# A decoder layer of 16 tiles: from one repeated step to an instruction order written out per engine

## What was changed

The `step` functions and their 22 steps are gone. Each engine's block calls the same stages, once for every tile, in a list written out in full: one list for each engine, of its own order. No instruction, buffer or wait is added or taken away (`wait` drops a wait for a count of zero, and where the count is never zero the code now calls `wait_ge` itself). In the middle the lists follow the old order up to swaps of neighbours that differ from tile to tile; at the start and the end more is moved. The core of the diff, TensorE's and VectorE's lists at both ends:

```diff
-def run_steps(step):
-
-    for s in range(STEPS):
-        step(lambda d: Tile(s - d) if 0 <= s - d < TILES else None)
+T = [Tile(t) for t in range(TILES)]
...
             def project_q(k):
-                wait(pe, ld_xT[k.slot], 16 * (k.pair + 1))
+                pe.wait_ge(ld_xT[k.slot], 16 * (k.pair + 1))
                 wait(pe, v_blocks, k.t)
...
-            def step(at):
-                on(at(1), project_kv)
-                on(at(3), project_out)
-                on(at(2), shift)
-                on(at(1), block_v)
-                on(at(5), turn_xq)
-                on(at(2), weigh_v, 0)
-                on(at(5), up, 0)
-                on(at(2), weigh_v, 1)
-                on(at(0), project_q)
-                on(at(6), turn_hq)
-                on(at(4), turn_y)
-                on(at(5), up, 1)
-                once(at(2), sum_weights)
-                on(at(6), down)
-                on(at(3), turn_k)
-                on(at(1), score)
-                on(at(2), turn_attn)
-
-            run_steps(step)
+            project_q(T[0])
+            project_kv(T[0])
+            score(T[0])
+            block_v(T[0])
+            project_q(T[1])
+            project_kv(T[1])
+            shift(T[0])
+            weigh_v(T[0], 0)
+            weigh_v(T[0], 1)
+            sum_weights()
+            block_v(T[1])
+            score(T[1])
+            project_q(T[2])
+            turn_attn(T[0])
+            project_kv(T[2])
...
+            turn_xq(T[14])
+            up(T[14], 0)
+            turn_hq(T[13])
+            turn_y(T[15])
+            up(T[14], 1)
+            down(T[13])
+            turn_xq(T[15])
+            up(T[15], 0)
+            up(T[15], 1)
+            turn_hq(T[14])
+            down(T[14])
+            turn_hq(T[15])
+            down(T[15])
...
-                on(at(0), turn_v)
...
-                on(at(0), k_to_dmajor)
-                once(at(1), weight_sums)
...
+            copy_q(T[0])
+            q_to_dmajor(T[0])
+            k_to_dmajor(T[0])
+            turn_v(T[0])
+            max_quads(T[0])
+            max_rows(T[0])
+            copy_q(T[1])
+            max_hi_part(T[0])
+            q_to_dmajor(T[1])
+            max_lo_part(T[0])
+            weight_sums()
+            turn_v(T[1])
+            k_to_dmajor(T[1])
+            weight_scales()
+            heads_to_tokens(T[0])
+            wkv_tables()
+            recip_sums(T[0])
+            normalise(T[0])
+            cut_weights(0)
...
+            residual(T[13], 2)
+            gate_up(T[14], 1)
+            moments(T[13], 2)
+            amax_of_x(T[15])
```

More of the change, by code:

```diff
@@ new lines, in _ @@
+            block_v(T[2])
+            weigh_v(T[1], 0)
+            project_q(T[3])
+            weigh_v(T[1], 1)
+            score(T[2])
+            turn_k(T[0])
+            project_kv(T[3])
+            turn_attn(T[1])
+            shift(T[2])
+            project_out(T[1])
+            block_v(T[3])
+            weigh_v(T[2], 0)
+            project_q(T[4])
+            weigh_v(T[2], 1)
+            turn_y(T[0])
+            score(T[3])
+            turn_attn(T[2])
+            turn_k(T[1])
@@ new lines, in _ @@
+            project_kv(T[4])
+            project_out(T[2])
+            shift(T[3])
+            turn_xq(T[0])
+            block_v(T[4])
+            up(T[0], 0)
+            weigh_v(T[3], 0)
+            project_q(T[5])
+            weigh_v(T[3], 1)
+            turn_y(T[1])
+            up(T[0], 1)
+            turn_k(T[2])
+            score(T[4])
+            project_kv(T[5])
+            turn_attn(T[3])
+            shift(T[4])
+            turn_xq(T[1])
+            project_out(T[3])
+            up(T[1], 0)
@@ new lines, in _ @@
+            block_v(T[5])
+            weigh_v(T[4], 0)
+            weigh_v(T[4], 1)
+            project_q(T[6])
+            turn_y(T[2])
+            up(T[1], 1)
+            turn_hq(T[0])
+            score(T[5])
+            down(T[0])
+            turn_k(T[3])
+            project_kv(T[6])
+            turn_attn(T[4])
+            project_out(T[4])
+            shift(T[5])
+            turn_xq(T[2])
+            block_v(T[6])
+            weigh_v(T[5], 0)
+            up(T[2], 0)
+            project_q(T[7])
@@ new lines, in _ @@
+            weigh_v(T[5], 1)
+            turn_hq(T[1])
+            turn_y(T[3])
+            up(T[2], 1)
+            down(T[1])
+            turn_k(T[4])
+            score(T[6])
+            project_kv(T[7])
+            turn_attn(T[5])
+            shift(T[6])
+            turn_xq(T[3])
+            project_out(T[5])
+            up(T[3], 0)
+            block_v(T[7])
+            weigh_v(T[6], 0)
+            project_q(T[8])
+            weigh_v(T[6], 1)
+            up(T[3], 1)
+            turn_hq(T[2])
@@ new lines, in _ @@
+            turn_y(T[4])
+            score(T[7])
+            turn_k(T[5])
+            down(T[2])
+            turn_attn(T[6])
+            project_kv(T[8])
+            project_out(T[6])
+            shift(T[7])
+            turn_xq(T[4])
+            block_v(T[8])
+            up(T[4], 0)
+            weigh_v(T[7], 0)
+            weigh_v(T[7], 1)
+            project_q(T[9])
+            turn_hq(T[3])
+            turn_y(T[5])
+            up(T[4], 1)
+            score(T[8])
+            turn_k(T[6])
@@ new lines, in _ @@
+            turn_attn(T[7])
+            down(T[3])
+            project_kv(T[9])
+            project_out(T[7])
+            shift(T[8])
+            turn_xq(T[5])
+            block_v(T[9])
+            weigh_v(T[8], 0)
+            up(T[5], 0)
+            weigh_v(T[8], 1)
+            project_q(T[10])
+            turn_y(T[6])
+            turn_hq(T[4])
+            score(T[9])
+            turn_k(T[7])
+            down(T[4])
+            up(T[5], 1)
+            project_kv(T[10])
+            turn_attn(T[8])
@@ new lines, in _ @@
+            shift(T[9])
+            project_out(T[8])
+            turn_xq(T[6])
+            block_v(T[10])
+            weigh_v(T[9], 0)
+            up(T[6], 0)
+            project_q(T[11])
+            weigh_v(T[9], 1)
+            turn_hq(T[5])
+            turn_y(T[7])
+            up(T[6], 1)
+            turn_k(T[8])
+            down(T[5])
+            score(T[10])
+            turn_attn(T[9])
+            project_kv(T[11])
+            project_out(T[9])
+            shift(T[10])
+            turn_xq(T[7])
@@ new lines, in _ @@
+            block_v(T[11])
+            up(T[7], 0)
+            weigh_v(T[10], 0)
+            project_q(T[12])
+            weigh_v(T[10], 1)
+            turn_hq(T[6])
+            up(T[7], 1)
+            turn_y(T[8])
+            score(T[11])
+            turn_k(T[9])
+            down(T[6])
+            project_kv(T[12])
+            turn_attn(T[10])
+            shift(T[11])
+            project_out(T[10])
+            block_v(T[12])
+            turn_xq(T[8])
+            weigh_v(T[11], 0)
@@ new lines, in _ @@
+            up(T[8], 0)
+            project_q(T[13])
+            weigh_v(T[11], 1)
+            turn_y(T[9])
+            up(T[8], 1)
+            turn_hq(T[7])
+            score(T[12])
+            turn_k(T[10])
+            turn_attn(T[11])
+            down(T[7])
+            project_kv(T[13])
+            project_out(T[11])
+            shift(T[12])
+            weigh_v(T[12], 0)
+            block_v(T[13])
+            turn_xq(T[9])
+            weigh_v(T[12], 1)
+            up(T[9], 0)
@@ new lines, in _ @@
+            project_q(T[14])
+            turn_hq(T[8])
+            turn_y(T[10])
+            up(T[9], 1)
+            turn_k(T[11])
+            down(T[8])
+            score(T[13])
+            turn_attn(T[12])
+            project_kv(T[14])
+            project_out(T[12])
+            shift(T[13])
+            turn_xq(T[10])
+            block_v(T[14])
+            up(T[10], 0)
+            weigh_v(T[13], 0)
+            project_q(T[15])
+            weigh_v(T[13], 1)
+            turn_hq(T[9])
@@ new lines, in _ @@
+            turn_y(T[11])
+            score(T[14])
+            up(T[10], 1)
+            turn_k(T[12])
+            down(T[9])
+            turn_attn(T[13])
+            project_out(T[13])
+            shift(T[14])
+            turn_xq(T[11])
+            project_kv(T[15])
+            up(T[11], 0)
+            weigh_v(T[14], 0)
+            weigh_v(T[14], 1)
+            turn_hq(T[10])
+            turn_y(T[12])
+            up(T[11], 1)
+            down(T[10])
+            turn_k(T[13])
+            score(T[15])
@@ new lines, in _ @@
+            turn_attn(T[14])
+            block_v(T[15])
+            project_out(T[14])
+            shift(T[15])
+            turn_xq(T[12])
+            weigh_v(T[15], 0)
+            up(T[12], 0)
+            weigh_v(T[15], 1)
+            turn_hq(T[11])
+            turn_y(T[13])
+            turn_k(T[14])
+            down(T[11])
+            up(T[12], 1)
+            turn_attn(T[15])
+            project_out(T[15])
+            turn_xq(T[13])
```

(265 more changed lines are left out.)

1019 lines of the change are left out of this document (850 added, 169 removed).

## The computation

```python
x = layernorm(x + attn(x))       # q, k, v of 256; per token, softmax over 16 x 16 heads of 16
x = layernorm(x + wkv(x, ctx))   # k = x, v = ctx: a decaying running sum over the 128 tokens
x = layernorm(x + ffn(x))        # 256 -> 2 x 704 -> 256

def attn(x):
    q, k = rope(x @ wq.T), rope(x @ wk.T)
    scores = einsum('bshd,bstd->bsht', q, k) / sqrt(16)    # heads against heads, token by token
    return einsum('bsht,bstd->bshd', softmax(scores), v) @ wo.T

def ffn(x):                       # activations rounded to 8 bits per token, weights to -1, 0, 1
    h = silu(bitlinear(x, w1)) * bitlinear(x, w2)
    return bitlinear(h, w3)
```

## Where the time went without the edit

| | before |
|---|---|
| time, median of 3 runs | 261.02 us (260.56 to 261.51) |
| span of the profiled execution | 260.4 us |
| TensorE busy | 208.2 us (80%), 3778 matmuls |
| VectorE busy | 217.7 us (84%), 544 instructions |
| ScalarE busy | 160.9 us (62%), 329 |
| GpSimd busy | 161.5 us (62%), 336 |
| VectorE busy, 0 to 20 us | 7.43 us |
| VectorE busy, 20 to 40, 40 to 60 us | 15.98, 17.95 us |
| VectorE busy, each 20 us from 80 to 200 us | 19.93 to 19.97 us |
| VectorE busy, 200 to 220 us | 16.13 us |
| TensorE's granted clock, 40 to 200 us; 200 to 220 us; 220 to 240 us | 1.00; 0.71; 0.50 |
| chain that ended last, by engine | TensorE 50%, VectorE 22%, issue 18%, ScalarE 4%, GpSimd 3% |

### Its profile

How to read it: one execution, slowest core, us unless ns; L and a number is a source line. 1 busy time by engine, 2 the same in 40 slices (tenths; PEclk the granted TensorE clock), 3 DMA queues, 4 the chain that set the end, 5 groups by cost and what they waited for, 6 DMA issues and landing times.

```text
span 260.4 us, 9989 instructions
## 1 busy us (share of the span) xinstructions
PE 208.2 (80%) x3778; PEld 139.9 (54%) x3778; DVE 217.7 (84%) x544; ACT 160.9 (62%) x329; POOL 161.5 (62%) x336
## 2 busy tenths in 40 slices
PE   1759699989899999999999999999997795625611
PEld 0235457657666666666666666766665662413310
DVE  2534987999999999999999999999999977686331
ACT  2212175446686877777777787777777665655631
POOL 0100007647866869696968778787777787876541
PEclk9986869999999999999999999999999757555665
DMA  6920002102020020212201120203020201000001
GB/s 194 369 66 23 3 1 65 58 7 64 4 64 3 3 83 23 65 29 58 61 26 43 44 71 17 84 3 83 5 63 3 63 3 40 10 13 21 0 20 42
DMA packets 11968, 12.34 MB, mean 47 GB/s; under 512 B 1872, under 2 KB 11152, under 8 KB 11920
## 3 DMA queue, kind: packets, MB, share of 16 engines
q1 hardware_dynamic: 11200, 11.67, 14.5%
q10 hardware_dynamic: 720, 0.03, 0.2%
HBM read 9.60 MB, written 2.10 MB: 45 GB/s over the span
## 4 chain that ended last, share of the span: by engine, by line
PE 50%; DVE 22%; issue 18%; ACT 4%; POOL 3%; DMA 1%; DVEq 1%; POOLq 0%; ACTq 0%
PE ps_qkv L393 13%; PE ps_s L429 9%; PE ps_o L476 5%; PE ps_w L379 4%; DVE amax_h L972 4%; PE ps_c L528 4%; DVE vT L863 3%; PE ps_a L514 3%; DVE qkD L858 3%; PE ps_b L514 3%; DVE gate L965 2%; DVE den_rec L941 2%; PE ps_o L379 2%; DVE wsum L1009 2%; PE ps_o L462 2%
## 5 line engine op out<-in xcount | busy, mean ns | idle before, releaser
L393 PE MATMUL ps_qkv<-wqkv,xT 128*128 128x512 f32 x64 | 35.5, 683 | 1.9 <-DVE qkv_tok L842 1.9
L733 POOL TENSOR_TENSOR var_eps<-mv,eps 128x1 f32<-128x1 f32 x48 | 9.2, 192 | 39.8 <-DVE mv L925 39.3
L745 POOL TENSOR_TENSOR hid<-gate,up_s 128x352 f32<-128x352 f32 x32 | 29.8, 932 | 2.1 <-ACT up_s L628 1.8
L736 POOL TENSOR_TENSOR rstd<-var_eps,minus_half 128x1 f32<-128x1 f32 x48 | 26.4, 551 | 3.8
L941 DVE RECIPROCAL den_rec<-frac 128x256 f32<-128x256 f32 x16 | 27.7, 1733 | 0.0
L429 PE MATMUL ps_s<-qkD 20*64 20x64 f32 x1024 | 23.9, 234 | 3.3 <-PE ps_s L429 3.3
L462 PE MATMUL ps_o<-probs,v_blk 64*32 64x64 f32 x1024 | 21.7, 225 | 4.6 <-DVE res L908 3.6
L577 ACT ACTIVATE qkv_tok<-ps_qkv 128x512 f32<-128x512 f32 x16 | 9.6, 598 | 25.3 <-PE ps_qkv L393 25.3
L387 PE MATMUL ps_qkv<-wqkv,xT 128*128 128x256 f32 x64 | 19.8, 431 | 6.1 <-DMA wqkv<-wqkv_in 5.3
L429 PEld LDWEIGHTS ps_s<-qkD 20*64 20x64 f32 x1024 | 19.8, 143 | 8.1 <-PE ps_s L429 5.1
L660 ACT ACTIVATE hqT<-ps_c 128x768 bf16<-128x768 bf16 x16 | 13.0, 811 | 16.4 <-PE ps_c L521 16.4
(11 more groups left out here) (110 smaller groups left out, 569.5 us busy)
## 6 DMA issues: line engine op xcount, KB each, us to landing
xT<-xT_in SPq DMA_DIRECT2D x16, 128.0 KB, 2.4
x_res<-x_in SPq DMA_DIRECT2D x16, 128.0 KB, 2.7
ctxT<-ctxT_in SPq DMA_DIRECT2D x16, 128.0 KB, 2.4
out<-y_out SPq DMA_DIRECT2D x16, 128.0 KB, 1.7
w_raw<-w_in SPq DMA_DIRECT2D x2, 704.0 KB, 6.7
wqkv<-wqkv_in SPq DMA_DIRECT2D x2, 384.0 KB, 4.2
w_raw<-w_in SPq DMA_DIRECT2D x1, 640.0 KB, 8.6
wo<-wo_in SPq DMA_DIRECT2D x1, 256.0 KB, 4.9
```

The costliest lines, as they stand in the source:

```text
L393: last = mm(ps_kv, xT[k.slot][:, h, :], wqkv[:, h, C:3 * C], start=h == 0, stop=h == 1)
L736: g.tensor_tensor(rstd[i][:], var_eps[i][:], minus_half[:], ALU.pow).then_inc(rstd_done[i], 1)
L745: g.tensor_tensor(hid[:, half * FH:(half + 1) * FH], gate[half][:], up_s[half][:], ALU.mult).then_inc(hid_done[half], 1)
```

## Timing with the edit

Slower: a run takes 3.3% more time than it did.

The changed kernel is slower: 270.03 us (median of 4 runs, 268.9 to 271.76) beside 261.26 us before (4 runs, 260.56 to 262.26); ratio 1.0326, interval 1.0274 to 1.0379. Forecast were 257.5 us and a range of 252.5 to 262.0 us.

The account below looks back on a forecast made before the run. VectorE was taken to bound the kernel in the middle, leaving only its idle time at the ends to win. Start 2.0 + end 1.1 + gaps 1.5 - irregular tiles 1.1 = 3.5 us gained, so 257.5 us, range 252.5 to 262.0 us.

Parts of the forecast that it names:

- each engine still does the same work: Full middle, VectorE busy over 19.9 us per 20 us stretch from 80 to 200 us: reordering removes nothing, only opens gaps.
- the irregular tiles of the middle: Full middle: tile-to-tile irregular order was estimated to cost about 0.1 us in each of 11 tiles, 1.1 us.
- The strongest way to the other side: Middle: tile-by-tile order makes saturated VectorE wait 0.5 us more in each of 11 tiles, 5.5 us, about 263.0 us; slower 0.22.
- the start gains 2.0 us: Start: second score, held behind weight_sums until 31.3 us, would come at about 29.3 us, an estimated gain of 2.0 us.
- the end gains 1.1 us: End: tile 15's second LayerNorm would begin at about 237.7 us instead of 238.81 us, a gain of 1.1 us.
- the gaps give 1.5 us: VectorE gaps at 40 to 60 and 200 to 240 us, 12.2 us idle together, give an eighth, 1.5 us.

## Looking back

### Why the prediction was wrong

**The main cause.** The new order lets GpSimd's elementwise instructions fall on three VectorE instructions that are held up beside them, and VectorE, full in the middle of the kernel, loses that time. In the changed kernel the copy that rounds the row maximum to bfloat16, the subtraction behind it and the scan over the tokens take 1.8, 2.8 and 1.4 us more in all, single ones up to 0.86 us where 0.17 us is usual and up to 1.95 us where 1.22 us is; VectorE's busy time grows from 217.7 to 223.5 us. GpSimd is held up in turn, and its busy time grows by 7.1 us. With these three replaced by reduces (the scan and the low part of the maximum left out of the computation) the new order took 260.01 us and the old order 262.11 us: the whole loss of 3.3% is gone (ratio 0.9913 to the unchanged kernel, 0.9876 to 0.9949, and 0.9975, 0.9916 to 1.0035). In the old order, with one of GpSimd's lines moved so that its product of gate and up falls on the rounding copy, the kernel took 271.56 us, and the time from one tile's scan to the next grew by 0.55 us in the middle, just what the copy did (0.21 to 0.76 us).

The Trainium skill (SBUF — State Buffer, section "Who interferes with whom") has a rule for this: VectorE and GpSimd share one pair of SBUF ports as an exclusive lock, held for a whole instruction, which VectorE needs for two SBUF inputs or for a two-port copy or cast, and on this chip never for a reduce. The traces agree in the main: the cast (the rounding copy) under GpSimd's product of 0.93 us ended 0.03 us after the product and took 0.76 us, and reduces beside the same product took 0.18 us. A scan, which the section does not name, that began 0.39 us before the product's end took 0.27 us longer, less than the full 0.39 us.

**That each engine still does the same work, so that another order can only open gaps.** This is the step that failed. The instructions are the same, but their durations are not a property of the instruction alone: the same 544 instructions kept VectorE busy 5.8 us longer. The prediction took each duration from the old trace, in which the order mostly kept the two engines apart: the subtraction never took more than 0.18 us there, the copy 0.21 us in the middle, 0.04 us over its free 0.17 us, at the tail of a GpSimd product. The old trace did hold the sign, one copy of 0.573 us under GpSimd's weighing of ctx. All 217.7 us of work were counted as fixed.

**That the irregular tiles of the middle cost about 0.1 us in each of 11, 1.1 us.** From the first scan to the last the kernel lost 8.7 us, 0.58 us from each scan to the next; 5.6 us of it is VectorE busy longer, 3.1 us VectorE idle more. The idle part went with the collisions: in the new order with the three steps as reduces VectorE was idle for 7.2 us of that stretch, 11.8 us in the changed kernel and 8.7 us in the old one. By which waits a held instruction turned into idle time was not followed.

**The strongest way to the other side, 0.5 us more of waiting in each of 11 middle tiles, 263.0 us.** It had the place right, a saturated VectorE in the middle, and by chance nearly the size per tile, but it named waits where the main part is stretched instructions, it counted 11 tiles, and it kept the gains of 4.6 us that the ends and gaps were to bring, so it still lay 7.0 us below the measured time. Its chance, 0.22, was too low for a kernel whose fullest engine has no slack.

**That the start gains 2.0 us**, by taking the second score out from behind the long sum of the weights. Seen in part: in the profiled execution the second score began at 29.65 us in place of 31.34 us, and the first scan 2.2 us earlier. But kernels with the new start began their first scan anywhere from 43.7 to 48.4 us, and the new start alone in front of the old order gave no gain (ratio 1.0029, 0.998 to 1.0078), so it isn't shown to be worth anything.

**That the end gains 1.1 us**, as tile 13's last residual, and with it tile 15's second LayerNorm, no longer stands behind tile 12's output. From the last scan on the kernel lost 1.4 us. The residual indeed no longer waited for that output (done at 244.2 us) but for its own matmuls, until 245.75 us, so the LayerNorm gained nothing. These came late at least in part because the collisions reach into the end: the last scan took 1.69 us in place of 1.29 us, and GpSimd's weighing of ctx, which began under it, 1.65 us in place of 0.73 us. With the three steps as reduces the same list took 31.0 us from the last scan on, beside 30.9 us in the old order, and the LayerNorm began 8.9 us after the last scan, 9.3 us in the old order and 10.3 us in the changed kernel. So 0.4 us of the 1.1 us is there once the collisions are gone, but the whole end is no shorter. The list also has the second half of tile 14's gate product ahead of the first, whose inputs were there at about 242.5 us; the two ran one after the other from 246.80 us for 1.81 us, with VectorE's maximum waiting behind them. What that costs was not tried by itself.

**That the gaps give 1.5 us**, an eighth of VectorE's idle time from 40 to 60 and from 200 to 240 us. No run isolates this term. VectorE's idle time in the same stretches fell from 12.1 to 10.1 us, but from 200 us on the changed kernel is several us behind and the stretches hold other work, so this shows no gain.

**How much of the loss is whose.** With the two small steps alone as reduces, 2.1% of the 3.3% stayed (268.25 us, beside 262.0 us for the unchanged kernel on that chip), as the scan and GpSimd's products then ran into each other more: VectorE was busy 218.9 us, and GpSimd's product of gate and up took 34.3 us in all in place of 31.4 us. How the rest divides between the scan being stopped and GpSimd being stopped by it was not separated.

### What to carry to other kernels

Before reordering an engine that is full, list which of its instructions have slowed beside another engine's, and check what will run there at that moment: an order can be a working arrangement that its author never wrote down. An order built from each instruction's free duration moves such pairs onto each other; look at the maximum duration of each group after the change, not at the median, and at the sum of busy time, which must not grow. Where a pair can't be kept apart, a form that doesn't collide (here a reduce for a copy) is the way out, but see what the freed engine hits next.

### What the runs showed of the hardware

- A VectorE instruction of 0.17 us took up to 0.86 us, and its own size didn't protect it: a subtraction of 16 elements per partition began at 144.12 us, 0.10 us after a GpSimd product of 352 elements, and ended at 144.98 us, 0.03 us after the product.
- It goes both ways: GpSimd's product of 0.93 us took up to 1.88 us when the scan had begun 0.07 us before it.
- TensorE's granted clock fell in the start of most executions, not in the same place: its mean was 0.81 and 0.66 from 20 to 30 and 30 to 40 us in the kernel before, 1.00 in both in the changed kernel, 0.67 and 0.66 with the new start alone. The first scan (or the reduce in its place) began between 43.7 and 48.4 us in the four kernels with the new start, and between 47.2 and 47.9 us in the four with the old one, so one trace of each can't price a change of 2 us there. The clock alone doesn't order them: the earliest, 43.7 us, had 0.84 and 0.83 in these two stretches, the changed kernel with 1.00 came at 45.1 us, and the latest, 48.4 us, had 0.96 and 0.53.
